# A graph layer on one core: the two spreads of a piece moved three slots apart, with its neighbours in between

**Profile.** How to read it: one execution, slowest core, us unless ns; L and a number is a source line. 1 busy time by engine, 2 the same in 40 slices (tenths; PEclk the granted TensorE clock), 3 DMA queues, 4 the chain that set the end, 5 groups by cost and what they waited for, 6 DMA issues and landing times. The chain is left out here.

```text
span 1252.1 us, 27538 instructions
## 1 busy us (share of the span) xinstructions
PE 1129.7 (90%) x8426; PEld 1016.4 (81%) x8427; DVE 529.8 (42%) x1488; ACT 340.2 (27%) x436; POOL 892.8 (71%) x936
## 2 busy tenths in 40 slices
PE   3778899998989999999976799999898999999998
PEld 3457788888979999988864689889898999998787
DVE  7965555445433333344325423233233333433432
ACT  4221111111355454322203500000014443432323
POOL 7557777777777777777735577777777777776775
PEclk9999999999979999998987999999997999999898
DMA  4354444444434444434424554555533444443444
GB/s 122 115 173 134 128 131 140 146 145 146 137 110 126 117 121 124 121 117 120 116 89 121 155 162 145 168 169 168 147 105 109 125 123 120 128 120 117 115 119 133
DMA packets 78437, 163.59 MB, mean 131 GB/s; under 512 B 16519, under 2 KB 48869, under 8 KB 78364
## 3 DMA queue, kind: packets, MB, share of 16 engines
q0 software_dynamic: 43680, 119.33, 33.1%
q1 hardware_dynamic: 34684, 43.27, 10.8%
HBM read 147.59 MB, written 14.95 MB: 130 GB/s over the span
## 5 line engine op out<-in xcount | busy, mean ns | idle before, releaser
L463 POOL DMA_INDIRECT rows<-in_x_dram,src_now x465 | 450.7, 969 | 172.8 <-issue 110.8
L463 POOL DMA_INDIRECT rows<-hidden,src_now x445 | 424.6, 954 | 158.1 <-issue 103.3
L1076 DVE TENSOR_TENSOR sums<-sums,bank 128x192 f32 x678 | 238.9, 352 | 537.5 <-PE bank L614 222.4
L598 PE MATMUL bank<-weights,packed 128*125 128x256 f32 x1216 | 302.7, 387 | 0.2
L627 PE MATMUL bank<-onehot,rows 128*128 128x96 f32 x1880 | 264.0, 289 | 19.3 <-DMA rows<-hidden,src_now 9.2
L674 PE MATMUL bank<-sums 128*128 128x192 f16 x2760 | 270.0, 248 | 9.9 <-DVE sums L1137 9.9
L614 PEld LDWEIGHTS bank<-onehot,rows 128*128 128x128 f32 x1760 | 241.9, 200 | 37.8 <-issue 19.7
L674 PEld LDWEIGHTS bank<-sums 128*128 128x128 bf16 x2760 | 238.4, 100 | 35.5 <-issue 12.1
L627 PEld LDWEIGHTS bank<-onehot,rows 128*128 128x128 f32 x1880 | 245.8, 205 | 24.6 <-issue 20.5
L614 PE MATMUL bank<-onehot,rows 128*128 128x96 f32 x1760 | 245.0, 283 | 19.0 <-DVE onehot L1069 6.5
L598 PEld LDWEIGHTS bank<-weights,packed 128*125 128x125 f32 x1216 | 216.8, 191 | 25.1 <-issue 0.6
(11 more groups left out here) (102 smaller groups left out, 395.8 us busy)
## 6 DMA issues: line engine op xcount, KB each, us to landing
quad_dram<-sums SPq DMA_DIRECT2D x40, 240.0 KB, 2.4
sums<-quad_dram SPq DMA_DIRECT2D x10, 960.0 KB, 5.3
rows<-in_x_dram,src_now POOLq DMA_INDIRECT x465
rows<-hidden,src_now POOLq DMA_INDIRECT x445
weights<-in_L_gnn_W_dram SPq DMA_DIRECT2D x16, 256.0 KB
own<-in_x_dram SPq DMA_DIRECT2D x20, 125.0 KB
hidden<-result SPq DMA_DIRECT2D x20, 125.0 KB
own<-hidden SPq DMA_DIRECT2D x20, 125.0 KB
```

Of the source, the lines that this page charges most:

```text
L463: return pool.indirect_dma_start(out=rows[:, buf, :], out_offset=None, in_=table, in_offset=bass.IndirectOffsetOnAxis(ap=index, axis=0))
L598: mm = pe.matmul(ps_out[:, :], packed[:, h, r, :], weights[:, r, h, :], start=(h, r) == parts[0], stop=False)
L1076: return dve.tensor_tensor(part, part, to, ALU.add)
```

**Timings so far.**

- median of 3 runs: 1254.67 us (1254.44 to 1255.6)
- profiled execution: time, span: 1253.97 us, 1252.1 us
- TensorE busy (PE): 1129.7 us, 90%
- GpSimd busy (POOL): 892.8 us, 71%
- VectorE busy (DVE): 529.8 us, 42%
- ScalarE busy (ACT): 340.2 us, 27%
- granted TensorE clock, mean: 0.955 of full speed

**Task.**

```python
def _rgcn_layer(x, W, self_w, b, src, dst, edge_type, num_nodes):
    xW = jnp.einsum('ni,rio->rno', x, W)
    msg = xW[edge_type, src]
    agg = jax.ops.segment_sum(msg, dst, num_segments=num_nodes)
    return agg + x @ self_w + b
...
h = jax.nn.relu(_rgcn_layer(x, W1, self_w1, b1, src, dst, edge_type, 2500))
out = _rgcn_layer(h, W2, self_w2, b2, src, dst, edge_type, 2500)
return _layernorm(x + out, axis=-1)          # x is (2500, 256), all float32
```

**Patch.** Piece c now has its first spread in slot 6 + 2c (first layer) or 1 + 2c (second) and its second three slots later, so that the spreads of neighbouring pieces alternate in the one PSUM bank; a spread waits for the subtraction of the spread before it, whichever piece that is of. ScalarE's cast for a spread stands one slot ahead of it, the subtraction is the first thing VectorE does in the slot after it. The refill of the index buffers (`stage`), until now last in every tenth slot, comes behind the subtraction in the slot after.

```diff
-    SPLIT_FROM = [6, 0]
-
-    split_at = [[[(c, j) for c in range(len(SPLIT)) for j in range(2) if SPLIT_FROM[layer] + 2 * c + 1 + j == slot]
-                 for slot in range(MIXED[layer])] for layer in range(2)]
+    SPLIT_FROM = [6, 1]
+    SPREADS = [sorted((SPLIT_FROM[layer] + 2 * c + 3 * j, c, j) for c in range(len(SPLIT)) for j in range(2))
+               for layer in range(2)]
+    spread_before = {(c, j): SPREADS[0][n - 1][1:] if n else None for n, (_, c, j) in enumerate(SPREADS[0])}
+    spread_number = {(c, j): n + 1 for n, (_, c, j) in enumerate(SPREADS[0])}
+
+    def parts_at(layer, slot):
+        return [(c, j) for s, c, j in SPREADS[layer] if s == slot]
...
             def spread_part(layer, c, j):                                   # TensorE
                 many, a, z = SPLIT[c]
                 pe.wait_ge([part_high, part_middle][j], PIECES_X * layer + c + 1)
-                if j:
-                    pe.wait_ge(rest_left, PIECES_X * layer + c + 1)
-                elif c:
-                    pe.wait_ge(parted, PIECES_X * layer + c)
+                if spread_before[c, j]:
+                    left, taken = spread_before[c, j]
+                    pe.wait_ge([rest_left, parted][taken], PIECES_X * layer + left + 1)
+                elif layer:
+                    pe.wait_ge(parted, PIECES_X * layer)
...
-                    for c, j in split_at[layer][i]:
+                    for c, j in parts_at(layer, i):
                         spread_part(layer, c, j)
...
-                    for c, j in split_at[layer][slot]:                      # ScalarE
-                        if j == 0:
-                            split(layer, c, 0)
-                            split(layer, c, 1)
+                    for c, j in parts_at(layer, slot + 1):
+                        split(layer, c, j)
...
-                dve.wait_ge(spread_out, 2 * (PIECES_X * layer + c) + j + 1)
+                dve.wait_ge(spread_out, 2 * PIECES_X * layer + spread_number[c, j])
...
                 for i in range(MIXED[layer]):                               # VectorE
+                    for c, j in parts_at(layer, i - 1):
+                        split(layer, c, j)
+                    if i and i % RING == 0:
+                        buf = (i - 1) // RING % 2
+                        dve.wait_ge(multiplied, M0 + T0 + i)
+                        stage(src_col, src_now, layer, i // RING + 1, buf).then_inc(staged, 1)
+                        stage(key_col, key_now, layer, i // RING + 1, buf).then_inc(keyed, 1)
...
-                    for c, j in split_at[layer][i]:
-                        split(layer, c, j)
...
-                    if i % RING == RING - 1:
-                        buf = i // RING % 2
-                        dve.wait_ge(multiplied, M0 + T0 + i + 1)
-                        stage(src_col, src_now, layer, i // RING + 2, buf).then_inc(staged, 1)
-                        stage(key_col, key_now, layer, i // RING + 2, buf).then_inc(keyed, 1)
```

More of the change, by code:

```diff
@@ L1154, in _ @@
                 hot_adds = layer * QUAD * QUADS[0]
+                assert MIXED[layer] % RING
                 for i in range(MIXED[layer]):
+                    for c, j in parts_at(layer, i - 1):
[5 more added lines that the diff above has]
+                        stage(key_col, key_now, layer, i // RING + 1, buf).then_inc(keyed, 1)
                     if i % BATCH == 0 and i + BATCH < MIXED[layer]:
```

**After the run.** New time over old: 0.9927, so faster.

The changed kernel takes 1246.41 us (median of four runs, 1243.41 to 1248.74) against 1254.66 us, 8.3 us less. The ratio is 0.9927, 95% interval 0.9909 to 0.9945. The time lies inside the range of 1230 to 1250 us, but the gain is little more than half of the 15 us forecast.

The account below looks back on a forecast made before the run. TensorE was taken to set the pace in the row-split stages and GpSimd's gathers past them, with VectorE limiting the gain. The terms 4 + 9 + 2 = 15 us took 1254.7 to 1240 us, range 1230 to 1250.

Parts of the forecast that it names:

- the gather turns TensorE's idle time in the stage into time of the whole kernel: Row-split stages of both layers: gathers starting earlier end the layer earlier; their 42.9 us waiting for TensorE caps the gain.
- The first layer's term of 4 us: First layer's split: VectorE, busy 17.16 of 20 us, leaves 14%, so 4 of TensorE's 10.9 us cast wait go.
- The second layer's term: Second layer's split, VectorE busy 13.63 of 20 us: 9 of 9.3 us cast wait go, plus about 2 us gather wait.
- the one bank as what stays: Both layers' splits: each spread still waits for the subtraction before it, one per slot, in the one PSUM bank; no size.
- VectorE limits the gain: Both layers' splits: subtractions stay almost where they stood in VectorE's order; it is busy 17.16 and 13.63 of 20 us.
- The strongest way to the other side: Landing buffers free two slots later; refills delay ScalarE's casts 2 us for 14 pieces, 28 us, giving 1268 us; slower 0.04.

**Why the prediction was right in its direction and forecast nearly twice the gain.**

**The main cause.** A piece of rows is cast by ScalarE, spread by a TensorE matmul into the one PSUM bank kept for it, and subtracted there by VectorE, and all of that once more for its second part. Before, one piece's subtraction, cast, second spread and second subtraction followed each other without a gap, and TensorE stood idle for 26.9 us waiting for casts. With a piece's two spreads three slots apart (a slot is the work around one gathered tile) the cast is done by the time it is wanted, and 7.9 us of that wait are left, 6.8 of them at the start of the second layer where rows have yet to land. But 11.6 us come back as a new wait: the spreads wait for 17.4 us instead of 5.8 for the subtraction that empties the one PSUM bank. Net TensorE gains 19.0 - 11.6 = 7.4 us, and the kernel 8.3 us (1254.66 to 1246.41). The order of ScalarE's queue alone does not do it: the kernel before with only that order changed took 1254.44 us, no gain.

Two things were not taken apart. The change also starts the first layer's spreads a slot earlier, moves the subtraction in VectorE's order and moves the refill of the index buffers; of these only the refill can be judged from the trace, where the gather's wait for the index buffers is 4.8 us and was 4.0, no gain. And part of the 8.3 us may go with the granted clock: its mean was 0.956 over the four runs, and 0.953 over 22 later runs of the kernel before, whose slowest, 1258.84 us, had 0.947 and whose fastest, 1248.55 us, had 0.958.

**That the gather turns TensorE's idle time in the stage into time of the whole kernel was right.** Its wait for TensorE fell by 3.3 and 7.7 us in the two stages, and the lead is kept to the end: 10.51 us at the second layer's 33rd gather, 10.50 at its last. The profiled execution was the fastest of four that spread from 1243.41 to 1248.74 us, so its lead is 2 us larger than that of the medians.

**The first layer's term of 4 us was nearly right, in part by luck.** About 3 us came, by the starts of the gathers. But the prediction let 4 of 10.9 us of cast wait go; 9.8 went (10.9 to 1.1 us), and 6.2 came back as waits for subtractions (1.7 to 7.9 us).

**The second layer's term failed:** the prediction let nearly all of the cast wait go there, 9 of 9.3 us, and 2 us more with it, 11 us in all; 7.3 us came. In that stage the waits for casts did go, but those for subtractions rose from 4.1 to 9.4 us. The prediction named the one bank as what stays and gave it no price.

**"VectorE limits the gain" holds for a part of the first layer's stage, and left out the single bank.** In the changed kernel VectorE is busy for 23.60 of 24 us from 36 to 60 us, and for 14.42 of 18 us from 60 to 78. But another run let the spreads alternate between two banks, with VectorE's work unchanged; to free the second, the row of numbers that VectorE compares with went from PSUM to SBUF. It took 1245.57 us, and the changed kernel with only that row moved took 1255.47 us, 9.9 us more. VectorE was as full from 36 to 60 us in both, 23.91 and 23.42 us. So the wait at the single bank held back about 10 us in the kernel with the row moved; with the row in PSUM it was not measured, and that it is more than the 6.4 us that the forecast was short is no proof that it explains all of them. That VectorE's subtractions carry weight was right: cut to 155 ns each, with most columns left out, they bring the changed kernel down by 14.1 us to 1232.26 us; a shorter subtraction frees both VectorE and the bank.

The Trainium skill's page "PSUM — Partial Sum Buffer", section "PSUM bank collisions raise a hardware error", says that two engines may not touch one bank in the same partitions at once, even at other columns. A spread of 512 columns fills a bank as this kernel declares it, so the second place was another bank on either count; no run here lets two engines meet in a bank.

**The strongest way to the other side did not come about.** It was to be slow refills of the landing buffers that hold up ScalarE's casts by 28 us. ScalarE waits 3.2 us for them in the first layer's stage, three times, and TensorE has a wait of 1.1 us for a cast there. In the second layer the buffers come free three slots later, not two as the prediction has it; there ScalarE waits for rows once, 5.7 us at the layer's start, and 5.5 us before.

**What to carry to other kernels.**

When steps of neighbouring pieces are interleaved to take a latency out of a chain, list what they still share, and price it as the wait that will end last next: here one PSUM bank gave back 11.6 of 19.0 us. A share over a whole stage hides where an engine is full: VectorE's 46.44 of 53 us (88%) from 34 to 87 us after are 23.60 of 24 from 36 to 60 and 14.42 of 18 from 60 to 78. And even a full engine need not be all that holds the kernel back: a second bank brought 9.9 us with VectorE's work unchanged. Before a buffer is moved to make room, look at which engine pays: VectorE's compare row, moved from PSUM to SBUF, cost the kernel 9.1 us, and it was GpSimd's gathers that got longer.

**What the runs showed of the hardware.**

Moving one operand of VectorE's compare from PSUM to SBUF left the compare at 655 ns and made GpSimd's gathers slower, in the mean 1002 and 975 ns in the two layers instead of 968 and 954. In the timeline of the changed kernel with that move alone, a gather that overlaps a compare:

```profile
504.52 0.96 POOL L470 DMA_INDIRECT rows<-in_x_dram,src_now  x1 [0.30 <-PE bank L621]
505.39 0.66 DVE L1075 TENSOR_TENSOR onehot<-iota,key_now 128x480 f32<-128x480 f32 x1 [0.52 <-PE bank L621]
...
505.78 1.09 POOL L470 DMA_INDIRECT rows<-in_x_dram,src_now  x1 [0.30 <-issue]
507.18 0.95 POOL L470 DMA_INDIRECT rows<-in_x_dram,src_now  x1 [0.30 <-issue]
```

The gather at 505.78 us starts while the compare runs and takes 1.09 us; the one at 504.52, during which the compare starts, takes 0.96. In the timeline's rows from 100 to 640 us some 50 gathers start while a compare runs; they take 1.10 us in the mean and the others 0.97. With the row in PSUM the two are alike, 0.95 and 0.96. The loss also lies where the gathers set the pace: with the row moved the kernel loses 6.6 us from the first layer's 40th gather to its last and 4.3 us from the second layer's 33rd to its last, and nothing in the two splits. That makes the longer gathers the likely reason for the 9.1 us; it was not tested apart.

The Trainium skill's page "SBUF — State Buffer", section "SBUF: two separate sides", states that GpSimd and VectorE share a pair of SBUF ports as a lock: of a VectorE operation with two SBUF inputs and a GpSimd operation that reads SBUF, the one that starts first keeps it for the whole instruction, and the other waits. The longer gathers agree with it in direction, but not in size: they are 0.15 us longer where 0.29 us of the compare were left in the mean. A compare that starts during a gather is not longer, 0.65 us.
